# Value products with turned operands, layer norms applied by ScalarE, and step sizes shared between ScalarE and GpSimd

### What does this kernel compute?

```python
def _layernorm(x, axis=-1, eps=1e-05):
    m = jnp.mean(x, axis=axis, keepdims=True)
    v = jnp.var(x, axis=axis, keepdims=True)
    return (x - m) / jnp.sqrt(v + eps)
...
        scores = jnp.einsum('bhsd,bhtd->bhst', q, k) * Dm[None]
        ret = jnp.einsum('bhst,bhtd->bhsd', scores, v)
        mu = jnp.mean(ret, axis=-1, keepdims=True)
        var = jnp.var(ret, axis=-1, keepdims=True)
        ret = (ret - mu) * jax.lax.rsqrt(var + EPS)
        ret = ret.transpose(0, 2, 1, 3).reshape(B, S, D)
        y = jax.nn.silu(h @ wg) * ret @ wo
...
        delta = jnp.einsum('blr,dr->bld', delta_r, dt_proj_w) + dt_proj_b
        delta = jax.nn.softplus(delta)
        A = -jnp.exp(A_log)
        return _selective_scan(x, delta, A, B, C, D)
...
    x = x + _L0_attn_a_ref(_layernorm(x, axis=-1), ...)
    x = x + _L0_ffn_ref(_layernorm(x, axis=-1), ...)
    x = x + _L0_attn_b_ref(_layernorm(x, axis=-1), ...)
    x = x + _L0_ffn_ref(_layernorm(x, axis=-1), ...)
    return x
```

### What does the change do?

The change has three parts, and the written order of the work in every engine's step is new throughout (the lists of calls are not shown but for TensorE's first lines).

1. Value products: the operands change places. The values of a pair of heads, with 16 zero columns beside each, are the stationary operand (128x32), the masked scores are streamed (128 columns), and the four pairs of a half write the four groups of 32 output partitions. The bank then holds features by tokens; a ScalarE copy and four transposes per chunk turn it back. The products with the carried state (L433) swap their operands too.
2. Layer norms: ScalarE applies scale and shift in one activation; GpSimd makes minus the mean and the shift from it.
3. Step sizes: the positive part is a ScalarE Relu, and the sum and the product are GpSimd operations.

```diff
@@ the value products @@
-        vtok = sb("vtok", [P, TT, D])
+        vpad = sb("vpad", [P, TT, HEADS // 2, 3 * DH])
+        vtok = vpad[:].rearrange("p t j (s e) -> p t j s e", s=3)[:, :, :, 0:3:2, :]
...
-                                            vtok[:, tt, f * P:(f + 1) * P], start=True, stop=True)
+                                            vtok[:, tt, 4 * f:4 * f + 4], start=True, stop=True)
...
-                    last = nc.tensor.matmul(banks[0][:, t * D + g * P:t * D + (g + 1) * P], qTd[:, g, tok],
-                                            retain[:, t, g, :], start=t == 0 and g == 0, stop=False,
+                    last = nc.tensor.matmul(banks[0][:, g * T + t * P:g * T + (t + 1) * P], retain[:, t, g, :],
+                                            qTd[:, g, tok], start=t == 0 and g == 0, stop=False,
...
-        def pe_values(pe, c, f, pair):
-            pe.wait_ge(probs_made, 8 * c + 4 * f + 2 * pair + 2)
-            for rg in (2 * pair, 2 * pair + 1):
-                for t in range(TT):
-                    for par in range(2):
-                        h = f * 8 + rg * 2 + par
-                        o = (t * 2 + par) * P
-                        last = nc.tensor.matmul(banks[0][:, t * D + h * DH:t * D + (h + 1) * DH],
-                                                probs[:, rg, o:o + P], vtok[:, t, h * DH:(h + 1) * DH],
-                                                start=False, stop=True, skip_group_check=True)
+        def pe_values(pe, c, f):
+            pe.wait_ge(probs_made, 8 * c + 4 * f + 4)
+            for t in range(TT):
+                for par in range(2):
+                    o = (t * 2 + par) * P
+                    for rg in range(4):
+                        last = nc.tensor.matmul(banks[0][32 * rg:32 * rg + 32, f * T + t * P:f * T + (t + 1) * P],
+                                                vpad[:, t, 4 * f + rg, DH * par:DH * par + 2 * DH],
+                                                probs[:, rg, o:o + P], start=False, stop=True, skip_group_check=True)
             last.then_inc(probs_used, 1)
+
+        @per_chunk
+        def pe_values_turn(pe, c):
+            pe.wait_ge(ret_copied, c + 1)
+            for ft in range(FT):
+                for tt in range(TT):
+                    last = nc.tensor.transpose(banks[0][:, tt * D + ft * P:tt * D + (ft + 1) * P],
+                                               retT[:, ft, tt * P:(tt + 1) * P], ident)
+            last.then_inc(ret_turned, 1)
...
+        def act_values(act, c):
+            act.wait_ge(probs_used, 2 * (c + 1))
+            nc.scalar.activation(retT.rearrange("p f t -> p (f t)"), banks[0][:], ACT.Copy).then_inc(ret_copied, 1)
@@ the layer norms @@
-        def dve_norm_apply(dve, c, n):
-            dve.wait_ge(n.done["rstd"], c + 1)
+        def act_norm_apply(act, c, n):
+            act.wait_ge(n.done["shift"], n.vars * (c + 1))
...
-                nc.vector.tensor_scalar(n.nrm[:, tt, :], src[:, tt, :], n.mv[:, tt, 0:1],
-                                        n.rstd[:, first + tt:first + tt + 1],
-                                        ALU.subtract, ALU.mult).then_inc(n.done["normed"], 1)
+                nc.scalar.activation(n.nrm[:, tt, :], src[:, tt, :], ACT.Identity,
+                                     bias=n.shift[:, first + tt:first + tt + 1],
+                                     scale=n.rstd[:, first + tt:first + tt + 1]).then_inc(n.done["normed"], 1)
...
             nc.gpsimd.tensor_tensor(n.rstd[:], n.var[:], const("half")[:, 0:n.var.shape[1]],
                                     ALU.pow).then_inc(n.done["rstd"], 1)
+            nc.gpsimd.tensor_tensor(n.minus[:], n.mv[:, :, 0], const("minus"), ALU.mult).then_inc(n.done["minus"], 1)
+            pool.wait_ge(n.done["rstd"], c + 1)
+            pool.wait_ge(n.done["minus"], c + 1)
+            for k in range(n.vars):
+                nc.gpsimd.tensor_tensor(n.shift[:, k * TT:(k + 1) * TT], n.minus[:], n.rstd[:, k * TT:(k + 1) * TT],
+                                        ALU.mult).then_inc(n.done["shift"], 1)
@@ the step sizes @@
+        def act_steps_positive(act, c):
+            act.wait_ge(dt_made, c + 1)
+            for ft in range(FT):
+                last = nc.scalar.activation(positive[:, ft, :], banks[5][:, ft * T:(ft + 1) * T], ACT.Relu,
+                                            bias=column("dtb", ft))
+            last.then_inc(dt_pos, 1)
...
+        def pool_steps_end(pool, c):
+            pool.wait_ge(dt_pos, c + 1)
+            pool.wait_ge(dt_ln, c + 1)
+            nc.gpsimd.tensor_tensor(delta[:, c % 2], delta[:, c % 2], positive, ALU.add).then_inc(delta_made, 1)
...
+        def pool_steps_times(pool, c):
+            pool.wait_ge(delta_made, c + 1)
+            after(pool, dbu_made, SP * c)
+            nc.gpsimd.tensor_tensor(du[:], delta[:, c % 2], full_scan[:], ALU.mult).then_inc(du_made, 1)
@@ TensorE's step, its first lines @@
         def pe_step(pe, i, low):
+            pe_values(pe, i - 1, 0)
+            pe_gate_up(pe, i - 2, f2, 2, low)
+            pe_down(pe, i - 4, f3, 3)
+            pe_gate_up(pe, i - 2, f2, 3, low)
+            pe_scores(pe, i - 1, 1, 1)
+            pe_down(pe, i - 4, f3, 4)
+            pe_collect(pe, i - 3, 3)
+            pe_gate_up(pe, i - 2, f2, 4, low)
+            pe_down(pe, i - 4, f3, 5)
+            pe_values(pe, i - 1, 1)
+            pe_gate_up(pe, i - 2, f2, 5, low)
+            pe_values_turn(pe, i - 1)
```

More of the change, by code:

```diff
@@ L44 @@
               headmask=(2688, 2816), even=(2816, 2817), odd=(2817, 2818), chunkdecay=(2818, 2820),
-              half=(2820, 2824))
-NCONST = 2824
+              half=(2820, 2824), minus=(2824, 2826))
+NCONST = 2826
 RING = 3
@@ L75, in shape_constants @@
     put("half", -0.5)
+    put("minus", -1.0)
     return c.astype(np.float32)
@@ L215, in program @@
         gated = sb("gated", [P, TT, D])
+        with ExitStack() as until_steps:
+            dr_hi, dr_lo = sb("dr_hi", [P, T], F32R, until_steps), sb("dr_lo", [P, T], F32R, until_steps)
         nrm_ffn, nrm_scan = sb("nrm_ffn", [P, TT, D]), sb("nrm_scan", [P, TT, D])
@@ L584, in act_keys_values @@
             act.wait_ge(kv_made, TT * c + tt + 1)
-            nc.scalar.activation(vtok[:, tt, :], banks[2 * tt][:, D:2 * D], ACT.Copy).then_inc(v_copied, 1)
+            if c == 0 and tt == 0:
+                act.wait_ge(cleared, 1)
+            nc.scalar.activation(vtok[:, tt], banks[2 * tt][:, D:2 * D].rearrange("p (j s e) -> p j s e", s=2, e=DH), ACT.Copy).then_inc(v_copied, 1)
         @per_chunk
@@ L705, in dve_norm_stats @@
             dve.wait_ge(*n.src_ready(c))
+            after(dve, n.done["shift"], n.vars * c)
             src = n.src(c)
@@ L720, in dve_norm_apply @@
         @per_chunk
-        def dve_norm_apply(dve, c, n):
-            dve.wait_ge(n.done["rstd"], c + 1)
+        def act_norm_apply(act, c, n):
+            act.wait_ge(n.done["shift"], n.vars * (c + 1))
             if n is n1:
-                after(dve, n2.done["turned"], c)
+                after(act, n2.done["turned"], c)
             elif n is n3:
-                after(dve, n4.done["turned"], c)
+                after(act, n4.done["turned"], c)
             elif n is n4:
-                dve.wait_ge(n3.done["turned"], c + 1)
+                act.wait_ge(n3.done["turned"], c + 1)
             elif n is n5:
-                after(dve, n5.done["turned"], c)
+                after(act, n5.done["turned"], c)
             else:
-                dve.wait_ge(n1.done["turned"], c + 1)
+                act.wait_ge(n1.done["turned"], c + 1)
             src = n.src(c)
@@ L910, in dve_steps_size @@
         @per_chunk
[L911 to L930, removed]
         def dve_scan(dve, c, n):
@@ L962, in pool_norm_stats @@
             pool.wait_ge(n.done["var"], n.vars * (c + 1))
-            if c == 0 and n is n1:
-                pool.wait_ge(small_loaded, 48)
+            after(pool, n.done["normed"], TT * c)
+            if n is n1:
+                after(pool, n.done["plain"], TT * c)
+                if c == 0:
+                    pool.wait_ge(small_loaded, 48)
             nc.gpsimd.tensor_tensor(n.rstd[:], n.var[:], const("half")[:, 0:n.var.shape[1]],
                                     ALU.pow).then_inc(n.done["rstd"], 1)
+            nc.gpsimd.tensor_tensor(n.minus[:], n.mv[:, :, 0], const("minus"), ALU.mult).then_inc(n.done["minus"], 1)
[4 more added lines that the diff above has]
+                                        ALU.mult).then_inc(n.done["shift"], 1)
         @per_chunk
@@ L1051, in pe_step @@
         def pe_step(pe, i, low):
+            pe_values(pe, i - 1, 0)
[10 more added lines that the diff above has]
+            pe_values_turn(pe, i - 1)
+            pe_down(pe, i - 2, f2, 0)
+            pe_collect(pe, i - 3, 4)
+            pe_down(pe, i - 2, f2, 1)
+            pe_down(pe, i - 2, f2, 2)
+            pe_down(pe, i - 2, f2, 3)
+            pe_down(pe, i - 2, f2, 4)
```

(232 more changed lines are left out.)

169 lines of the change are left out of this document (40 added, 129 removed).

### What does the profiler show before the change?

How to read it: one execution, slowest core, us unless ns; L and a number is a source line. 1 busy time by engine, 2 the same in 40 slices (tenths; PEclk the granted TensorE clock), 3 DMA queues, 4 the chain that set the end, 5 groups by cost and what they waited for, 6 DMA issues and landing times.

```text
span 757.8 us, 11805 instructions
## 1 busy us (share of the span) xinstructions
PE 649.6 (86%) x4384; PEld 589.0 (78%) x4384; DVE 587.1 (77%) x1264; ACT 296.3 (39%) x619; POOL 390.8 (52%) x270
## 2 busy tenths in 40 slices
PE   0776988989979998999899999999999987964747
PEld 0675987878969997999799878998898976954626
DVE  4645966699658998897979887996898879965743
ACT  3402201732236434643274327532653254425311
POOL 0102111476445865585457644773567547855950
PEclk9955999897789999998999989996998899985858
DMA  8500000322004210421032103220222022203200
GB/s 318 176 0 1 1 1 1 93 76 56 2 3 127 70 42 8 135 70 43 1 114 80 61 1 114 70 70 1 86 70 64 21 68 91 81 2 125 89 23 15
DMA packets 26922, 46.82 MB, mean 62 GB/s; under 512 B 2800, under 2 KB 9456, under 8 KB 26736
## 3 DMA queue, kind: packets, MB, share of 16 engines
q1 hardware_dynamic: 26864, 46.05, 18.9%
HBM read 43.68 MB, written 2.36 MB: 61 GB/s over the span
## 4 chain that ended last, share of the span: by engine, by line
PE 59%; DVE 19%; issue 8%; POOL 6%; DMA 4%; ACT 4%; SPq 1%; POOLq 0%; DVEq 0%; ACTq 0%
PE bank L299 25%; PE bank L351 13%; PE bank L446 8%; DVE hbuf L939 5%; PE bank L509 4%; PE bank L418 4%; DVE n_stats L708 2%; POOL hbuf L986 2%; PE bank L317 2%; DVE gated L736 2%; DMA xr<-x_dram 2%; POOL hbuf L998 1%; POOL n_rstd L965 1%; ACT bank L640 1%; DMA raw_qkvg<-w_qkvg_dram 1%
## 5 line engine op out<-in xcount | busy, mean ns | idle before, releaser
L939 DVE TENSOR_TENSOR_SCAN hbuf<-bank,hstate,hbuf 128x256 f32<-128x256 f32 x256 | 177.5, 735 | 20.9 <-ACT bank L640 14.6
L986 POOL TENSOR_TENSOR hbuf<-du,b_rep 128x1024 f32<-128x1024 f32 x64 | 151.9, 2380 | 76.1 <-DVE du L928 46.6
L640 ACT ACTIVATE bank<-delta,a_neg 128x256 f32<-128x256 f32 x256 | 111.7, 469 | 134.8 <-DVE hbuf L939 132.0
L998 POOL TENSOR_TENSOR hbuf<-hbuf,c_rep 128x1024 f32<-128x1024 f32 x64 | 151.8, 2373 | 5.2
L299 PE MATMUL bank<-in_f_hi,gu_hi 128*128 128x256 f32 x384 | 118.6, 334 | 12.8 <-DVE hid L766 6.5
L351 PE MATMUL bank<-dn_int,hid 128*128 128x256 f32 x384 | 107.3, 422 | 1.4 <-DVE hid L766 1.3
L299 PE MATMUL bank<-in_f_lo,gu_hi 128*128 128x256 f32 x384 | 106.8, 303 | 0.0
L299 PEld LDWEIGHTS bank<-in_f_hi,gu_hi 128*128 128x128 f32 x384 | 81.8, 213 | 20.9 <-DVE hid L766 10.5
L567 ACT ACTIVATE hid<-bank,gate_half 128x256 f32<-128x256 f32 x96 | 44.9, 468 | 118.3 <-PE bank L299 118.3
L351 PEld LDWEIGHTS bank<-dn_int,hid 128*128 128x128 f32 x384 | 75.3, 209 | 12.8 <-DVE hid L766 2.0
L509 PE MATMUL bank<-cst,hbuf 128*128 128x128 f32 x512 | 75.1, 298 | 11.4 <-POOL hbuf L998 11.4
(11 more groups left out here) (155 smaller groups left out, 1313.4 us busy)
## 6 DMA issues: line engine op xcount, KB each, us to landing
b_rep<-bc_dram SPq DMA_DIRECT2D x64, 256.0 KB, 3.4
c_rep<-bc_dram SPq DMA_DIRECT2D x64, 256.0 KB, 3.4
xr<-x_dram SPq DMA_DIRECT2D x8, 256.0 KB, 5.9
out_dram<-xr SPq DMA_DIRECT2D x8, 256.0 KB, 2.1
raw_w<-w_dram SPq DMA_DIRECT2D x2, 768.0 KB, 11.3
raw_gu<-w_gu_dram SPq DMA_DIRECT2D x2, 768.0 KB, 12.6
raw_qkvg<-w_qkvg_dram SPq DMA_DIRECT2D x2, 512.0 KB, 7.1
cst<-consts_dram SPq DMA_DIRECT2D x1, 1024.0 KB, 9.5
```

Source lines behind the costliest of these rows:

```text
L640: nc.scalar.activation(banks[6][:, ft * T:(ft + 1) * T], delta[:, c % 2, ft, :], ACT.Exp, scale=a_neg[:, k:k + 1]).then_inc(decay_made, 1)
L939: nc.vector.tensor_tensor_scan(h, banks[6][:, ft * T:(ft + 1) * T], h, hstate[:, n, ft:ft + 1], ALU.mult, ALU.add).then_inc(scanned, 1)
L986: nc.gpsimd.tensor_tensor(hbuf[:, g % 3], du[:].unsqueeze(1).to_broadcast([P, 2, FT, T]), b_rep[:, g % RING].unsqueeze(2).to_broadcast([P, ...
L998: nc.gpsimd.tensor_tensor(h, h, c_rep[:, g % RING].unsqueeze(2).to_broadcast([P, 2, FT, T]), ALU.mult).then_inc(outs_made, 1)
```

### What were the times without the change?

| what | before |
|---|---|
| median of 3 runs | 754.52 us (754.48 to 763.75) |
| the profiled execution, its own time | 759.6 us |
| span of the profiled execution | 757.8 us |
| TensorE (PE) busy | 649.6 us, 86% of the span |
| VectorE (DVE) busy | 587.1 us, 77% |
| GpSimd (POOL) busy | 390.8 us, 52% |
| ScalarE (ACT) busy | 296.3 us, 39% |
| mean granted TensorE clock | 0.885 of full speed |
| chain that ended last, by engine | PE 59%, DVE 19%, issue 8%, POOL 6%, DMA 4%, ACT 4% |

### What was predicted before the run?

TensorE was taken to set the pace, busy 77.3 of 80 us. Saving 36 to 50 us on value products, less about 12 us of costs, gave 726 us from 754.5, range 703 to 756 us.

### Did it help?

Slower: a run takes 0.92% more time than it did.

The changed kernel takes 758.79 us (median of 20 runs, 754.64 to 762.88); the kernel before took 754.5 us in 20 runs beside it. The ratio is 1.0092, with a 95% interval of 1.0067 to 1.0117: slower by a little under 1%. The profiled execution took 762.26 us, its span is 760.5 us.

The account below looks back on a forecast made before the run.

Parts of the forecast that it names:

- a saving of 36 to 50 us on TensorE: Value products of a chunk, 8.5 us on the chain: swapped operands save 4.5 to 6 us per chunk over eight chunks.
- The cost term: About 12 us off: new waits, two GpSimd passes ahead of a scan, longer norm chains, pipeline filling and emptying.
- the step from TensorE's saving to the run: Steady step: TensorE, busy 77.3 of 80 us, sets the pace, so work taken from it shortens the run.
- That the column groups overlap: Turned value products: four output column groups at least halve 7.1 us per chunk, to between 1.8 and 3.6 us.
- The rival path to a slower kernel, no overlap: Value products save only 0.9 us per chunk, about 3 us per step exposed: about 771 us; slower by over 2%: 0.12.
- That work moved off VectorE mostly does not matter: Steady step: work moved from VectorE to ScalarE or GpSimd mostly does not shorten the run while VectorE stays under TensorE's pace.
- The two GpSimd passes ahead of a chunk's scan: Step sizes on GpSimd: two passes of up to 1.27 us each before a chunk's scan, counted within the 12 us.

### Why was the prediction wrong?

The forecast was 726 us, faster by about 4%; measured were 758.79 us, slower by 0.9%. The forecast took a saving of 36 to 50 us on TensorE and took off about 12 us for all costs. The cost term failed, and so did the step from TensorE's saving to the run.

**The main cause.** The 12 us held nothing for operations that nobody moved, and these made the kernel slower than before instead of faster. In each steady step of the changed kernel three short VectorE operations on SBUF data (an update of the carried state, a squaring in the group norm's root, and the variance of a layer norm) stretch to about 2 us: a GpSimd pass of about 2.4 us is running, and they end when it ends (0.19 us became 2.22 us for the squaring of 128x32 values). They lie on the chain that sets the step. With GpSimd held back by two added waits until the state update and the squaring were done, and nothing else changed, the kernel took 744.59 us instead of 758.79: faster than before by 1.9%, not slower by 0.9%. With the variance cleared as well, by putting the reciprocal root behind it ahead of GpSimd's pass, it took 739.89 us, faster than before by 2.5%; the intervals of the two ratios overlap (0.9744 to 0.9885 and 0.9695 to 0.9809), so what the third operation is worth is not shown. The Trainium skill, page "SBUF — State Buffer", section "Who interferes with whom", says that a VectorE instruction with two SBUF inputs contends with a GpSimd instruction that reads SBUF, and that the second to start fully blocks; the trace agrees for the squaring, 438.40 against 438.35 us for the two ends. The variance reads one SBUF tensor only, which that sentence does not cover, but it ends with GpSimd's pass in the same way, 405.04 against 405.01 us. The runs show the blocking and its price; that it happens at a port is the page's word.

**The second thing** is the step of the prediction that sized the gain. It said that 4.5 to 6 us saved per chunk are 36 to 50 us of the run. The saving itself was sized well: the value products fell from 8.5 to 2.0 us per chunk, and TensorE's busy time by 41.8 us. But what the run makes of it depends on the order of work around it. With the value products alone in the kernel before, TensorE was 53.4 us less busy and the kernel only 1.5% faster (743.49 us): TensorE then waited 10.5 us for masked scores, 13.4 us more for the group norm and 9.8 us more for the gated hidden values. All three come from VectorE, which was busy 69.3 of 80 us already before; that its load makes these waits is argued and not shown. With the old value products put back into the changed kernel it took 814.64 us, so there the saving is worth 56 us, more than was forecast. From that side it is the costs that were mis-sized: without the turned products the moves and the new order cost 60 us over the kernel before (814.64 against 754.5 us), where about 12 us were taken off. The two terms do not simply add up. The forecast missed by 33 us; the two operations behind the waits account for 14 of them, and how the rest divides between the terms stays open.

**That the column groups overlap** was right, and stronger than forecast: 32 products took 1.01 us, 32 ns each against 111 ns one by one, 3.5 times faster where "at least halve the time" was said. The Trainium skill, page "TensorE: Matmul & The Clock Gate", "Part 3: Packing small matmuls — row/col tiling", says that products whose outputs lie in distinct 32-partition groups run in the array at once; the trace agrees. The stationary operand also shrank from 128 to 32 columns, and no run separates the two; but products of 512 columns start 0.23 us apart in the changed kernel (from 403.36 us), 58 ns for 128 columns, so 32 ns point to overlap, whatever the lighter weights gave. The rival path to a slower kernel, no overlap, did not occur.

**That work moved off VectorE mostly does not matter** failed in both directions. Putting the norms back on VectorE in the new order made the kernel 793.14 us, so the move is worth 34 us there; making all the moves in the old order gave 785.48 us against 743.49 without them. The same move is worth 34 us in one order and, with the step sizes, costs 42 us in the other: in these runs its price went with its place in each engine's order, not with its duration. The two GpSimd passes ahead of a chunk's scan, which the prediction counted as a cost, are worth nothing measurable: with the step sizes back on VectorE the kernel took 759.9 us.

**What could have been seen** is the stretch of operations that nobody moved. The carried-state update averaged 600 ns before though its median is 347 ns, and a norm application of 128x256 averaged 709 ns where others took 410. The allowance of 12 us for all costs was too small for the 14.2 us of this alone.

What stays open: how much the new order costs or gives by itself. With all three parts it is 27 us faster than the old order (758.79 against 785.48 us), with one choice of places in each; no run has the new order without the moves.

### What carries over to other kernels?

When a saving is taken from the busiest engine, look in the very stretch for the second busiest, and measure the saving in the order of work that will hold it: about 50 us less of TensorE's time were worth 11 us of the run in one order here and 56 us in another. When VectorE and GpSimd both work on SBUF data, compare an operation's mean with its median, and its end with the ends of GpSimd's passes: the short ones that averaged several times their median here had waited for GpSimd, and two waits that let GpSimd start a long pass after them gave 14.2 us. Moving work to an idle engine also moves when that engine's long passes run.

### What did the runs show of the hardware that was not expected?

The 16-column value products went with a lower TensorE clock. Windows of 2 us before (length, then busy and count of TensorE, its weight load, VectorE, ScalarE and GpSimd; granted clock; DMA), around the 16 of them from 420.81 us and the 32 from 434.57 us:

```profile
420.00:422.00 2.00, 2.00 (x24) 1.86 (x24) 1.14 (x3) 0.95 (x3) 0.20 (x1) 1.00 0.22 75
422.00:424.00 2.00, 2.00 (x14) 2.00 (x14) 2.00 (x4) 0.73 (x2) 0.62 (x2) 0.68 0.22 56
424.00:426.00 2.00, 2.00 (x7) 1.28 (x5) 2.00 (x5) 0.74 (x3) 1.93 (x1) 0.50 0.03 8
...
434.00:436.00 2.00, 2.00 (x20) 2.00 (x20) 2.00 (x5) 0.47 (x1) 2.00 (x2) 1.00 0.00 0
436.00:438.00 2.00, 2.00 (x13) 2.00 (x13) 1.78 (x4) 0.87 (x2) 1.79 (x3) 0.59 0.00 0
438.00:440.00 2.00, 2.00 (x9) 1.91 (x10) 0.86 (x2) 0.48 (x1) 1.13 (x1) 0.50 0.00 0
```

The granted clock fell from 2.4 to 1.2 GHz (0.50) there with TensorE busy for 2.00 of 2 us. After, behind the turned products, it stays at full speed, and falls where TensorE had stood idle, here in the group norm:

```profile
432.00:434.00 2.00, 2.00 (x36) 1.80 (x26) 1.97 (x4) 0.85 (x2) 1.92 (x3) 1.00 0.38 129
...
440.00:442.00 2.00, 0.41 (x4) 0.41 (x5) 1.95 (x5) 0.00 (x0) 0.00 (x0) 1.00 0.00 0
442.00:444.00 2.00, 2.00 (x9) 1.54 (x8) 1.81 (x3) 1.34 (x3) 0.63 (x2) 0.52 0.00 0
```

So part of the 8.5 us on the chain went with the lower clock: the last 32 old products, in which it fell, took 4.90 us, 153 ns each, and the 16 ahead of them, at full clock, 1.69 us, 106 ns each. Over the whole run the mean granted clock was 0.885 before and 0.905 with the turned products alone in the kernel before; it was 0.889 in the changed kernel and 0.877 with the old products put back into it.
